# A DLRM tower with a three-layer CIN: the first two chunks get other orders of work, the weights' low parts are read from PSUM, and the first rows are spread by a mask

**Trace summary.** How to read it: one execution, slowest core, us unless ns; L and a number is a source line. 1 busy time by engine, 2 the same in 40 slices (tenths; PEclk the granted TensorE clock), 3 DMA queues, 4 the chain that set the end, 5 groups by cost and what they waited for, 6 DMA issues and landing times.

```text
span 948.6 us, 12043 instructions
## 1 busy us (share of the span) xinstructions
PE 931.6 (98%) x3188; PEld 598.5 (63%) x3188; DVE 897.3 (95%) x836; ACT 588.2 (62%) x708; POOL 749.0 (79%) x513
## 2 busy tenths in 40 slices
PE   6889999999999999999999999999999999999999
PEld 3456666666666666666666666666666666666665
DVE  4889999999999999999999999999999999999981
ACT  2566666566666656666665666666666666666654
POOL 6788888888888888888888888888888888876520
PEclk9999999999999999999999999999999999999999
DMA  6854553555345345535534553454455445445000
GB/s 207 324 165 177 195 179 125 186 193 187 129 183 189 132 167 190 193 122 183 192 131 166 190 195 135 169 196 139 154 190 195 132 171 191 152 148 188 1 1 0
DMA packets 44703, 153.24 MB, mean 162 GB/s; under 512 B 10024, under 2 KB 23208, under 8 KB 28297
## 3 DMA queue, kind: packets, MB, share of 16 engines
q1 hardware_dynamic: 34440, 148.05, 42.4%
q0 software_dynamic: 8192, 2.11, 2.2%
q10 hardware_dynamic: 2048, 2.82, 0.8%
HBM read 148.75 MB, written 4.20 MB: 161 GB/s over the span
## 4 chain that ended last, share of the span: by engine, by line
PE 93%; POOL 2%; issue 1%; ACT 0%; DVE 0%; POOLq 0%
PE banks L943 78%; PE banks L953 11%; PE banks L1046 1%; PE banks L967 1%; POOL plow L457 1%; POOL gathered L446 1%; PE banks L959 1%; PE banks L1054 0%; PE banks L969 0%; POOL zsq L464 0%; ACT kept L563 0%; ACT pfull L563 0%; ACT whole L729 0%; ACT parts L624 0%; DVE parts L804 0%
## 5 line engine op out<-in xcount | busy, mean ns | idle before, releaser
L457 POOL TENSOR_TENSOR plow<-pfull,phigh 128x1024 fp32r<-128x1024 f32 x192 | 456.3, 2392 | 95.0 <-ACT phigh L585 89.8
L446 POOL DMA_INDIRECT gathered<-in_tables,rows_now x256 | 247.1, 965 | 65.6 <-issue 53.6
L943 PE MATMUL banks<-whole,w_whole 128*128 128x512 f32 x640 | 295.7, 592 | 2.7 <-DVE whole L767 2.7
L585 ACT CAST phigh<-pfull 128x1024 fp32r<-128x1024 f32 x192 | 201.3, 1048 | 101.1 <-DVE pfull L767 98.5
L585 ACT CAST dhigh<-banks 128x1024 fp32r<-128x1024 f32 x160 | 162.3, 1014 | 142.2 <-DVE banks L767 138.5
L767 DVE TENSOR_TENSOR pfull<-xsh,banks 128x1024 f32<-128x1024 f32 x192 | 232.7, 1213 | 0.0
L767 DVE TENSOR_TENSOR banks<-xsh,banks 128x1024 f32<-128x1024 f32 x160 | 196.0, 1225 | 5.9 <-ACT banks L563 4.7
L767 DVE TENSOR_TENSOR whole<-xsh,banks 128x1024 f32<-128x1024 f32 x160 | 194.2, 1214 | 4.2 <-ACT banks L563 4.2
L776 DVE TENSOR_TENSOR dlow<-banks,dhigh 128x1024 fp32r<-128x1024 f32 x160 | 194.8, 1217 | 3.5 <-ACT dhigh L585 3.5
L943 PE MATMUL banks<-phigh,w_high 128*128 128x512 f32 x384 | 189.5, 493 | 2.3 <-POOL plow L457 2.3
L943 PEld LDWEIGHTS banks<-whole,w_whole 128*128 128x128 f32 x640 | 120.5, 189 | 108.5 <-issue 95.5
(11 more groups left out here) (67 smaller groups left out, 631.9 us busy)
## 6 DMA issues: line engine op xcount, KB each, us to landing
xsh<-x_scratch SPq DMA_DIRECT2D x128, 1024.0 KB, 6.2
xall<-x_scratch SPq DMA_DIRECT2D x31, 256.0 KB, 3.0
gathered<-in_tables,rows_now POOLq DMA_INDIRECT x256, 5.3
x_scratch<-gathered SPq DMA_DIRECT2D x124, 32.0 KB
wt_sb<-in_wt SPq DMA_DIRECT2D x2, 512.0 KB
pfull<-in_w_split ACTq DMA_DIRECT2D x1, 768.0 KB, 4.9
pfull<-in_w_split ACTq DMA_DIRECT2D x1, 640.0 KB, 6.0
w_whole<-in_w_whole ACTq DMA_DIRECT2D x1, 384.0 KB, 6.7
```

Of the source, the lines that this page charges most:

```text
L446: pool.indirect_dma_start(out=gathered[s][:, n * EMBED:(n + 1) * EMBED], out_offset=None, in_=tables, in_offset=bass.IndirectOffsetOnAxis( ...
L457: nc.gpsimd.tensor_tensor(plow[k][:, :, :], pfull[:, k, :, :], phigh[k][:, :, :], ALU.subtract).then_inc(low["P"], 1)
L585: nc.scalar.copy((phigh if kind == "P" else dhigh)[k][:, :, :], full).then_inc(high[kind], 1)
L943: done = nc.tensor.matmul(y, w, z, start=start and m == 0, stop=stop and m == len(terms) - 1)
```

**Timings so far.**

- time, median of 3 runs: 950.15 us (949.99 to 950.34)
- the profiled execution's own time: 950.43 us
- its span: 948.6 us
- PE busy: 931.6 us, 98%
- DVE busy: 897.3 us, 95%
- POOL busy: 749.0 us, 79%
- ACT busy: 588.2 us, 62%
- chain that ended last: PE 93%, POOL 2%, issue 1%
- granted TensorE clock: 1.00
- stretch 0 to 26.4 us: PE / DVE busy: 17.94 / 11.71 us
- stretch 182 to 900 us: PE / DVE busy: 718.0 / 712.5 us
- stretch 900 to 948.6 us: PE / DVE busy: 45.66 / 24.66 us

**Task.**

```python
def _cin_forward(x, Ws, bs):
    x0 = x
    h = x
    xs = []
    for i in range(n_layers):
        z = (x0[:, :, None, :] * h[:, None, :, :]).reshape(B, F * G, E)
        y = jax.nn.relu(jnp.einsum('oc,bce->boe', Ws[i], z) + bs[i][None, :, None])
        if i != n_layers - 1:
            half = y.shape[1] // 2
            x_keep, h = (y[:, :half, :], y[:, half:, :])
        else:
            x_keep, h = (y, y)
        xs.append(x_keep)
    return jnp.sum(jnp.concatenate(xs, axis=1), axis=2)
...
e = jnp.stack([tbl_0[ids[:, 0]], ..., tbl_31[ids[:, 31]]], axis=1)
z = _L0_rec_ref(e, L0_rec_W0, L0_rec_b0, L0_rec_W1, L0_rec_b1, L0_rec_W2, L0_rec_b2)
h = jnp.concatenate([z.reshape(z.shape[0], -1), dense_ctx], axis=1)
h = jnp.maximum(h @ W_top1 + b_top1, 0.0)
h = jnp.maximum(h @ W_top2 + b_top2, 0.0)
y = h @ W_top3
```

**Patch.**

1. ScalarE copies the raw weights of layers 1 and 2 from SBUF into free PSUM banks, and VectorE takes the low parts from there. Those of layer 2 are taken after layer 0 of chunk 0, and both halves of the rows are spread ahead of those of layer 1.
2. The rows are spread by one AND with a mask for each half (the mask comes by a new small DMA), in place of a memset and four copies for each half.
3. Chunk 0 makes pair 3 ahead of 2 and 7 ahead of 6 in layer 1, and pair 1 ahead of 3 in layer 2; TensorE's order follows. Chunk 1's first pair of layer 1 is made inside chunk 0's layer 2, and its next are 2, 1, 3.
4. GpSimd's gathers for chunks 2 and 3 are placed at other points between its low parts; the rows of chunk 2 are staged, and its first gather is issued, ahead of chunk 0's first low part. In chunk 1 no gather of chunk 4 is issued any more; chunk 2 issues it.
5. ScalarE's order in chunk 0 changes (`copy_x` ahead of the high part of pair 5, `pass_on0` ahead of pair 2's), and the warm-up matmuls write another bank.

```diff
 FIRST_BLOCKS = [1, 3, 0, 2]
-FIRST_MADE = {1: [2, 3, 6, 7, 0, 1, 4, 5], 2: [3, 1, 0, 4, 2]}
-FIRST_USE = {1: [2, 6, 3, 7, 1, 0, 4, 5], 2: [3, 0, 1, 4, 2]}
+FIRST_MADE = {1: [3, 2, 7, 6, 0, 1, 4, 5], 2: [1, 3, 0, 4, 2]}
+FIRST_USE = {1: [2, 3, 6, 7, 1, 0, 4, 5], 2: [3, 1, 0, 4, 2]}
+SECOND_MADE = [0, 2, 1, 3, 4, 5, 6, 7]
 WARM_UP, KEEP_WARM = 6, 2
...
 
-def dlrm_tower(nc, tables, ids, field_base, dense_t, w0a, w0b, w0sq, masks, picks,
+def dlrm_tower(nc, tables, ids, field_base, dense_t, w0a, w0b, w0sq, masks, picks, groups,
                w1_whole, w1_split, w2_whole, w2_split,
...
 
+        banks = ctx.enter_context(nc.psum_tensor("banks", [128, 8, COLS], fp32))
         flat = pfull[:, :, :, :].rearrange("p s t n -> p (s t n)")
...
                 .rearrange("p (t m) -> p t m", m=MAPS) for n in (1, 2)}
+        w_banks = {1: (0, 3), 2: (5, 8)}
+        w_psum = {n: banks[:, a:b, :].rearrange("p s n -> p (s n)")[:, 0:n_split[n]]
+                  .rearrange("p (t m) -> p t m", m=MAPS) for n, (a, b) in w_banks.items()}
         w0a_sb = whole[2][:, 0, :].rearrange("p (t m) -> p t m", m=MAPS)
...
 
-        banks = ctx.enter_context(nc.psum_tensor("banks", [128, 8, COLS], fp32))
         y0, y1, y2 = (banks[:, n, :] for n in range(3))
...
         picks_loaded = sem("picks_loaded")
+        groups_loaded = sem("groups_loaded")
         first_gathered = [sem(f"first_gathered{h}") for h in range(2)]
-        cleared = sem("cleared")
         first_spread = sem("first_spread")
...
             sp.dma_start(ids_sb[:, :], ids).then_inc(ids_loaded, 16)
+            sp.dma_start(own_group[:, :], groups).then_inc(groups_loaded, 16)
             sp.dma_start(pick, picks).then_inc(picks_loaded, 16)
...
                 if starts_at_zero(c):
+                    gather_two(0, 1)
                     for g in [g for g in FIRST_MADE[1] if KIND[1][g] == "P"]:
                         take_low(1, c, s, g)
-                    pool.wait_ge(rows_ready, 3)
-                    pool.wait_ge(first_spread, 2)
-                    free_buffer(0, 0)
-                    stage_rows(2, 0)
-                    rows_there()
-                    gather_two(0, 2)
+                    gather_two(1, 2)
                     take_square_low(1)
-                    gather_two(2, 2)
+                    gather_two(3, 3)
                     take_low(2, c, s, 1)
-                    gather_two(4, 1)
+                    gather_two(6, 1)
                     take_low(2, c, s, 4)
-                    gather_two(5, 3)
+                    gather_two(7, 1)
                     free_buffer(1, 0)
...
 
-                begun = 0 if isinstance(c, int) and c == 1 else LEAD
+                begun = 0 if isinstance(c, int) and c <= 2 else LEAD
+                begins = 0 if isinstance(c, int) and c <= 1 else LEAD
                 take_low(1, c, s, 0)
-                if not begun:
+                if isinstance(c, int) and c == 1:
                     rows_there()
                 take_low(1, c, s, 3)
-                gather_two(begun, 2 - begun)
+                fed = 2 if begins else 1
+                gather_two(begun, fed - begun)
                 take_low(1, c, s, 4)
                 take_low(1, c, s, 7)
-                gather_two(2, 3)
+                gather_two(fed, 3)
                 if not is_last(c):
                     take_square_low(c + 1)
-                gather_two(5, 3)
-                if three_ahead:
+                gather_two(fed + 3, 3)
+                if three_ahead and begins:
                     free_buffer(b, next_turn)
...
                 take_low(2, c, s, 1)
-                if three_ahead:
+                if three_ahead and begins:
                     rows_there()
...
                         gather(b, n, gather_done[b])
+                elif three_ahead:
+                    gather_two(7, 1)
                 take_low(2, c, s, 4)
+                if three_ahead and not begins:
+                    free_buffer(b, next_turn)
+                    stage_rows(c + 3, b)
+                    rows_there()
 
...
                 gather(1, n, gather_done[1])
+            pool.wait_ge(rows_ready, 3)
+            pool.wait_ge(first_spread, 2)
+            free_buffer(0, 0)
+            stage_rows(2, 0)
+            rows_there()
             for c in range(UNROLL):
...
             act.wait_ge(weights_staged, 2 * 16)
-            for n in (1, 2):
-                nc.scalar.copy(wh[n][:, :, :], wraw[n]).then_inc(high_weights, 1)
+            nc.scalar.copy(wh[1][:, :, :], wraw[1]).then_inc(high_weights, 1)
+            nc.scalar.copy(w_psum[1], wraw[1]).then_inc(weights_in_psum, 1)
+            nc.scalar.copy(wh[2][:, :, :], wraw[2]).then_inc(high_weights, 1)
             for h in range(2):
...
                         store_group(act, 1, 1, j)
-                    for g in (0, 1, 4, 5):
+                    for g in (0, 1, 4):
                         take_high(1, c, s, g)
                     copy_x(1, 1, 0)
+                    take_high(1, c, s, 5)
                 else:
...
                     take_high(2, c, s, 0)
+                    take_high(2, c, s, 4)
+                    pass_on0(1)
+                    take_high(2, c, s, 2)
                     keep1(c, a)
-                else:
-                    take_high(2, c, s, 0)
-                    keep1(c, a)
-                    take_high(2, c, s, 1)
-                if not first:
-                    after_layer2(c - 1, b)
-                take_high(2, c, s, 4 if first else 2)
+                    keep0(1, b)
+                    return
+                take_high(2, c, s, 0)
+                keep1(c, a)
+                take_high(2, c, s, 1)
+                after_layer2(c - 1, b)
+                take_high(2, c, s, 2)
                 if last:
...
                     pass_on0(c + 1)
-                take_high(2, c, s, 2 if first else 4)
+                take_high(2, c, s, 4)
                 if not last:
...
             square(0, 0, 0)
+
+            act.wait_ge(made["W"], 1)
+            nc.scalar.copy(w_psum[2], wraw[2]).then_inc(weights_in_psum, 1)
             pass_on0(0)
...
                                     ALU.add).then_inc(rows_ready, 1)
-            nc.vector.memset(spread[:, :], 0).then_inc(cleared, 1)
             dve.wait_ge(w0_loaded, 4 * 16)
...
                 dve.wait_ge(high_weights, 1 + n)
-                nc.vector.tensor_tensor(wl[n][:, :, :], wraw[n], wh[n][:, :, :],
+                dve.wait_ge(weights_in_psum, n)
+                nc.vector.tensor_tensor(wl[n][:, :, :], w_psum[n], wh[n][:, :, :],
                                         ALU.subtract).then_inc(low_weights, 1)
...
                 for g in pairs:
-                    if first_of_block((FIRST_MADE if starts_at_zero(c) else MADE)[1], g):
+                    if first_of_block(FIRST_MADE[1] if starts_at_zero(c) else MADE[1], g):
                         dve.wait_ge(xsh_loaded[s % 2][in_block(g)], LOADED * (turn + 1))
...
                 else:
-                    layer1(c, s, turn, MADE[1][:4])
+                    if isinstance(c, int) and c == 1:
+                        layer1(c, s, turn, SECOND_MADE[1:4])
+                    else:
+                        layer1(c, s, turn, MADE[1][:4])
                     take_low(1, c, s, 1)
...
                 if first:
+                    make(2, c, s, 1)
                     make(2, c, s, 3)
-                    make(2, c, s, 1)
                     make(2, c, s, 0)
...
                     make(2, c, s, 2)
+                    dve.wait_ge(h1_ready, 2)
+                    layer1(1, 1, 0, SECOND_MADE[:1])
                     take_low(2, c, s, 2)
...
                 dve.wait_ge(first_gathered[h], 16 * PER_GROUP // 2)
-                for j in range(GROUPS):
-                    rows, n = slice(j * FIELDS, (j + 1) * FIELDS), PER_GROUP * EMBED // 2
-                    copied = nc.vector.tensor_copy(
-                        spread[rows, (2 * j + h) * n:(2 * j + h + 1) * n], gathered[0][rows, h * n:(h + 1) * n])
-                copied.then_inc(first_spread, 1)
+                n = PER_GROUP * EMBED // 2
+                nc.vector.tensor_tensor(
+                    spread[:, :].bitcast(i32).rearrange("p (j h n) -> p j h n", h=2, n=n)[:, :, h, :],
+                    gathered[0][:, h * n:(h + 1) * n].bitcast(i32).unsqueeze(1).to_broadcast([128, GROUPS, n]),
+                    own_group[:, :].unsqueeze(2).to_broadcast([128, GROUPS, n]),
+                    ALU.bitwise_and).then_inc(first_spread, 1)
 
...
 
-            dve.wait_ge(cleared, 1)
+            dve.wait_ge(groups_loaded, 16)
             spread_out(0)
+            spread_out(1)
             take_weights_low(1)
-            spread_out(1)
-            take_weights_low(2)
             dve.wait_ge(xall_loaded[0], 16)
...
             nc.vector.tensor_tensor(zsq[:, :], sqpart[:, :], sqhigh[:, :], ALU.subtract).then_inc(sq_low, 1)
+            take_weights_low(2)
 
...
 
```

(14 more changed lines are left out.)

**Forecast.** VectorE paces TensorE at the start, the only part the change can affect: 3.8 us on VectorE including the spread's 1.0, and 1.6 of 5.58 us idle left, give about 4.0 us off 950.15: 946.2 us, range 944.5 to 948.6.

**After the run.** Run time stayed within half a per cent, down by 0.29%.

The changed kernel takes 947.60 us (median of 9 runs, 947.27 to 948.45) against 950.30 us (949.99 to 951.19) for the kernel before in the same comparison. The ratio is 0.9971, with a 95% interval of 0.9962 to 0.9981: 2.7 us, or 0.29%, less. The forecast was 946.2 us, 4.0 us less than before; the time lies inside the range, but the gain is two thirds of the forecast.

The account below looks back on a forecast made before the run.

Parts of the forecast that it names:

- only the start matters: TensorE has no gap from about 65 us to the last chunk, so a shift of that point reaches the end in full.
- the spread brings 1.0 us on VectorE: Second spread before layer 1: starts 0.5 us sooner, AND some 0.4 us against 0.92; picks, layer 0, first h 1.0 us sooner.
- GpSimd's first low part: GpSimd's first low part at the start was to come some 2 us sooner, letting TensorE follow.
- the wait of 1.11 us for chunk 1's tiles: VectorE's wait between 26.4 and 70 us: chunk 1's rows, arriving earlier, were to remove all 1.11 us.
- the wait of 1.68 us is filled: VectorE's wait between 26.4 and 70 us: ScalarE's new order and the early pair were to fill all 1.68 us.
- the low parts from PSUM free GpSimd's gathers: Gather beside the low weights back from 2.52 us to near 0.95, so chunk 1's rows arrive 2 to 3 us sooner.
- 1.6 us of TensorE's idle would be left: Of TensorE's 5.58 us idle between 26.4 and 70 us, 1.6 stays, as VectorE makes chunk 1's second W pair late.
- the moved gathers might leave chunk 3 or 4 late: Strongest way to slower: reordered gathers make VectorE wait some 3 us more than gained, for 953 us; slower given 0.04.

**Why the prediction's range held and two of its terms did not.**

**The main cause.** The kernel is 2.7 us faster mainly because VectorE, on which TensorE waits from chunk 0's layer 2 to chunk 1's second W pair, lost an idle gap of 1.68 us there, and because GpSimd's low parts no longer come late behind it. TensorE ran without a gap to the last chunk from 65.39 us on before and from 59.17 us on after, so the shift of that point reached the end in full. With chunk 1's first pair moved back behind chunk 0's last low part, and nothing else different, the gain fell from 2.70 to 1.60 us and a VectorE wait of 1.08 us came back. With GpSimd's old gather places alone it fell to 2.01 us, and TensorE waited 0.79 us for a low part. These two carry 1.8 of the 2.7 us if they add up; put back alone, the old order of pairs, the old spread and the low parts from SBUF gave no difference that can be measured, and ScalarE's new order was not run alone. In the two traces the shift reads 2.85 of 3.1 us of span: 0.76 us ahead of chunk 0's layer 2, 1.62 from the gap and 0.47 from GpSimd.

**That only the start matters: right.** In all eight traces, to TensorE's start of chunk 1's second W pair add the wait for GpSimd's low part behind it where there is one: the rest of the span is 886.3 to 886.6 us in each (times in us; each kernel below the second is the changed one with that one thing different; h2, the input of layer 2, is what ScalarE makes from TensorE's layer 1):

| kernel | VectorE's first product | its wait for chunk 1's tiles | layer 2 of chunk 0 on VectorE | second W pair on TensorE | later wait for GpSimd | span |
|---|---|---|---|---|---|---|
| before | 25.03 | 1.11 | 42.49 | 61.55 | 0.47 | 948.6 |
| changed | 25.19 | 0 | 41.73 | 59.17 | 0 | 945.5 |
| five warm-ups | 24.34 | 1.71 | 41.09 | 58.52 | 0.66 | 945.8 |
| old spread | 24.83 | 0 | 41.39 | 58.84 | 0 | 945.2 |
| pair not early | 25.25 | 0.89 | 41.80 | 60.31 | 0 | 946.8 |
| GpSimd's old gather places | 24.91 | 0 | 41.45 | 58.90 | 0.79 | 946.3 |
| old pair order | 24.38 | 2.06 | 41.85 | 59.29 | 0 | 945.8 |
| low parts from SBUF | 25.40 | 0.85 | 41.97 | 59.41 | 0 | 945.8 |

From layer 2 to the second W pair it is 17.43 to 17.45 us wherever VectorE has no wait in between; it was 19.06 before, and is 18.51 with the pair moved back.

**That the spread brings 1.0 us on VectorE: wrong.** The AND took 0.42 us in place of 0.92, as was said, but it started only 0.23 us sooner and not 0.5, because the rows landed then; it was done 0.73 us sooner. And the forecast went from the spread to the picks, the products that use it, without asking what TensorE did. Before the change TensorE stood only 0.54 us for the second spread, so the spread alone could win no more. In the changed kernel it stood not at all: six warm-up products took 8.05 us from 6.86 us, and the picks followed with no gap. First weights 0.24 us later and warm-ups 0.32 us longer had used up the 0.54, and the first product came 0.16 us later. With one warm-up less it did come 0.85 us sooner, and the kernel was 0.3 us faster, inside the scatter; in the profiled execution VectorE waited 1.71 us for chunk 1's tiles, and TensorE 0.66 us for GpSimd. With the old spread of a memset and four copies put back the gain was 2.65 us, against 2.70. So the 1.0 us was worth nothing that can be measured. GpSimd's first low part, for which the forecast gave some 2 us, started at 27.57 us in place of 28.55, 0.98 sooner.

**That the wait of 1.11 us for chunk 1's tiles goes and is gain: wrong.** It went in the changed kernel's trace, but it wasn't the last limit even before: there VectorE stood another 0.44 us for h2 right behind chunk 1's two products, so TensorE's layer 1 set the start of layer 2. With the tiles sooner, that wait grew to 1.51 us. Layer 2 began 0.76 us sooner, where the spread and this wait together were to give 2.1; the missing 1.3 us are the whole distance between the forecast gain of 4.0 us and the measured 2.7. And the 0.76 is luck as far as the forecast goes, for it comes from a step that was counted only as an earlier low part: with the new order of pairs, 16.54 to 16.57 us pass from VectorE's first product to layer 2 in the five kernels in which h2 came last, against 17.46 before and 17.47 with the old order back. That is 0.92 us, less the 0.16 by which the first product came later. In the time the order doesn't show: with the old one back it changed by 0.16 us, in a profiled execution where the tiles held VectorE for 2.06 us. The tiles' wait isn't gone for good either. Their loads were issued at 33.66 us before and at 31.59 to 32.77 us after the change, and still in four of the seven later traces VectorE waited 0.85 to 2.06 us for them. Which of the two limits ends last thus changes from one execution to the next.

**That the wait of 1.68 us is filled: right.** It went, and 1.62 us reached the second W pair. The early pair is 1.10 us of it by the run without it. The other half microsecond is probably ScalarE's new order (with the pair moved back the wait is 1.08 us and not 1.68); that was not run alone.

**That the low parts from PSUM free GpSimd's gathers: right, and worth nothing that can be measured.** Taken from SBUF again, two gathers took 1.37 and 1.70 us in place of 0.94, and chunk 1's rows were stored 1.40 us later; one gather of before had taken 2.52. The Trainium skill, page "SBUF — State Buffer", section "SBUF: two separate sides", says that VectorE and GpSimd share one pair of SBUF ports under a lock, which a VectorE operation with two SBUF inputs takes as well, but only against a GpSimd operation that reads SBUF. The traces agree, if the gather counts as such a reader (it takes its row numbers from SBUF): the same subtraction takes 1.75 us from either memory, and only from SBUF does the gather beside it stretch. The time changed by 0.15 us, because the tiles which those gathers feed were not what layer 2 waited for last: h2 came 0.59 us behind them.

**That 1.6 us of TensorE's idle would be left: too little.** Between 26.4 and 70 us 4.17 us are left, of which 1.29 lie ahead of layer 1's first product at 27.69 us, since the pair with which TensorE opens is now made second, and 1.31 ahead of chunk 1's second W pair. Part of the gain doesn't show as idle at all: TensorE's busy time fell by 1.6 us with the same 3188 instructions.

**That the moved gathers might leave chunk 3 or 4 late: it did not happen.** Between 66 and 900 us TensorE waits for nothing in the changed kernel, and VectorE for no DMA.

**What to carry to other kernels.**

Before a shorter producer is counted as gain, read how long its consumer waits for it: here TensorE waited 0.54 us for the spread, and 1.0 was counted. Before a wait is counted as gain, look for the one just behind it: the 0.44 us for h2 stood in the trace of before, and said that the tiles' 1.11 us would bring nothing alone. The surest term was an idle gap on the pacing engine that a piece of later work could fill.

**What the runs showed of the hardware.**

The six warm-up products took 6.82 to 8.40 us, although the profile's clock row stands at 9 tenths or more and the granted clock reads 1.00 in all stretches. Weight loads of the changed kernel, between warm-up products:

```profile
10.44 0.34 PEld L1024 LDWEIGHTS banks<-w 128*128 128x128 f32 x1 [0.52 <-issue]
11.29 0.34 PEld L1024 LDWEIGHTS banks<-w 128*128 128x128 f32 x1 [0.52 <-issue]
12.15 0.22 PEld L1024 LDWEIGHTS banks<-w 128*128 128x128 f32 x1 [0.52 <-issue]
12.60 0.19 PEld L1024 LDWEIGHTS banks<-w 128*128 128x128 f32 x1 [0.24 <-issue]
13.03 0.19 PEld L1024 LDWEIGHTS banks<-w 128*128 128x128 f32 x1 [0.24 <-issue]
```

They start 0.85 us apart at first and 0.43 us apart later, a factor of two, after an engine that had stood idle up to 6.86 us. The Trainium skill, page "TensorE: Matmul & The Clock Gate", section "Part 1: The HAM clock gate", has the engine begin at 1.2 GHz and go to 2.4 GHz when busy; the spacing agrees. The step came at 12.15 us here, but at 9.75 us in the run with the old spread, whose first product had started 0.33 us sooner. In the five traces with the mask and six warm-ups the first product of layer 1 so lay between 24.38 us (warm-ups of 7.09 us) and 25.40 us (8.40 us). Where h2 came last behind it, such a shift reaches the span in full: between the kernel with the old spread and the one with the low parts from SBUF the first product moves from 24.83 to 25.40 us, layer 2 from 41.39 to 41.97, the span from 945.2 to 945.8. In the two traces with it below 24.4 us the tiles took part of it up.

Undisturbed, most gathers here take 0.94 us. One that starts well inside a VectorE operation with two SBUF inputs is done 0.81 to 0.83 us after that operation's end, however long this is. In the kernel before, the gather of 2.52 us ended at 16.57 us, beside this subtraction, which ended at 15.76:

```profile
14.00 1.76 DVE L816 TENSOR_TENSOR w_low<-pfull,w_high 128x1536 fp32r<-128x1536 f32 x1
```

The two stretched gathers of the kernel with the low parts from SBUF ended at 18.16 and 23.90 us, their subtractions at 17.33 and 23.08. The AND of the changed kernel has two SBUF inputs as well and does the same on a small scale:

```profile
12.79 0.43 DVE L909 TENSOR_TENSOR kept<-gathered,own_group 128x256 int32<-128x256 int32 x1 [3.99 <-DMA gathered<-in_tables,rows_now]
...
12.93 1.11 POOL L453 DMA_INDIRECT gathered<-in_tables,rows_now  x1 [0.30 <-issue]
```

With one operand in PSUM the subtraction held nothing: the gather beside it took 0.94 us.
